# Sixty products of ones set into TensorE's waits, and one turn moved ahead of two products, in a two-layer decoder kernel

## The chip, the core and the metric

The kernel runs on one core of one Trainium2 chip. The metric is the device time of one execution in microseconds (us). The kernel before takes 677.5 us, the median of three runs (676.32, 677.50 and 677.67).

## What is computed

The reference is a decoder of two layers over 1024 tokens of 128 features, with a context of 6404 rows. Each part is added to the running `x`:

```python
x = x + _L0_attn_ref(_layernorm(x, axis=-1), ...)             # local attention over windows of three tokens, both ways
x = x + _L0_xattn_ref(ctx_1024, _layernorm(x, axis=-1), ...)  # attention of 1024 queries to 6404 context rows
x = x + _L0_ffn_ref(_layernorm(x, axis=-1), ...)              # a real product equal to fft, mixing, inverse fft
x = x + _L1_attn_ref(_layernorm(x, axis=-1), ...)             # causal attention, 16 heads
x = x + _L1_xattn_ref(_layernorm(x, axis=-1), ctx_1024, ...)  # a second attention to the context
x = x + _L1_ffn_ref(_layernorm(x, axis=-1), ...)              # 8 experts of width 512, the best 2 of each token, and a shared one
return x
```

## The kernel before

The program is written engine by engine. Each engine runs its list of instructions strictly in the written order, and semaphores (`wait_ge`, `then_inc`) tie the lists together. Tokens lie in 8 tiles of 128; a "quarter" is two tiles. TensorE (PE) writes to eight PSUM banks, `PS[:, bank, :]`. An ordinary product of float32 operands leaves two records in the trace, a turn (transpose) or a product of 16-bit operands leaves one.

The stages in the order of time are these. **The head** (`opening_pe` and its partners on the other engines) computes the local attention in three chunks of 342 tokens. For the first chunk, `local_sums(pe, 0)` (L383) adds the exponentials, VectorE (DVE) inverts them (L390), ScalarE (ACT) repeats them (L395), `local_spread(pe, 0)` (L401) spreads them, DVE divides (L424), and `join(pe, 0)` (L449 to L451) projects the result; next on PE are the scores of the third chunk (L360), which DVE reduces (L367). Then `early_turn(pe, 3, 0)` (L467) turns two tiles, ACT keeps them (L477), and `early_fold(pe, 0)` (L507 to L511) makes the queries of the cross attention.

**The first cross attention** goes over 26 blocks of context for each of four quarters: scores on PE (L942 to L944), a copy by ACT (L1029), maxima by DVE (L1051, L1054). In its opening, PE also turns lots of the context (L176), whose results DVE copies to `CT` (L183).

**Between the attentions** (`glue_pe`) the last quarter is turned (`turn`, L1236), projected (`project_out`, L1248 and L1249), normalized and mixed (`mix`, L1405 and L1406), and projected for the causal attention (`project_rows`, L1375). Each turn waits for ACT's normalized tiles (L1316) or for the turn before it to be kept (L1241).

**The gate.** After the causal attention and the second cross attention the experts begin (`expert_pe`). The last quarter is normalized by ACT (L2118), turned by `expert_turn(pe, 3)` (L2128), kept twice by ACT (`expert_keep`, L2133 and L2134), and its low part is computed by DVE (L2138); `gate` (L2199) and `shared` (L2205) are products with the tokens. DVE then computes the rounding rests of the experts' hidden values (L2409, L2412) and the two best experts of each token in one long list, which ends in the rests (the second L2412) that the products of `output(0, 1)` (from L2224) wait for.

One function exists already for unused products. `keep_clock(pe, bank, count)` (L561 to L564) multiplies ones by ones into a PSUM bank that nobody reads:

```python
pe.matmul(PS[:, bank, 0:2 * P], ONES16[:, 0:P], ONES16[:, :], start=True, stop=True)
```

The kernel before calls it twice at the start, with 48 and with 6 products.

Of the kernel before, what the change touches and what calls it, by code (L numbers as in the profile page):

```python
# [13 lines left out]
P = 128  # L14
# [34 lines left out]
def decoder_kernel(nc, a, out):  # L49


    with ExitStack() as ctx:
# [7 lines left out]
        PS = ctx.enter_context(nc.psum_tensor("PS", [P, 8, HALF], F32))  # L60
# [236 lines left out]
        at = KT * P  # L297
# [29 lines left out]
        def project(pe, n):  # L327
            i, c = PIECES[n]
            own = piece_tokens(c)
            pe.wait_ge(s_gk, 1 if c == 0 else 2)  # L330
            earlier = [m for m in range(n) if PIECE_BANK[m] == PIECE_BANK[n]]
            if earlier:
                pe.wait_ge(s_lq, earlier[-1] + 1)
            w = ("L0_attn_Wq", "L0_attn_Wk", "L0_attn_Wv")[i]
            pe.matmul(PS[:, PIECE_BANK[n], 0:own.stop - own.start], W[w], XT[:, own], start=True, stop=True).then_inc(s_lp, 1)
# [222 lines left out]

        ONES16 = ONES[:, :].bitcast(F16)

        def keep_clock(pe, bank, count):  # L561

            for _ in range(count):
                pe.matmul(PS[:, bank, 0:2 * P], ONES16[:, 0:P], ONES16[:, :], start=True, stop=True)  # L564

        def opening_pe(pe):
            pe.wait_ge(s_const, 5)
            keep_clock(pe, 0, WARM)
            pe.wait_ge(s_sq, 16)
            opening_turn(pe, 0)  # L570
            project(pe, 0)
            project(pe, 1)
            keep_clock(pe, 0, WARM // 8)
            opening_turn(pe, 1)
            local_scores(pe, 0)
            for n in range(2, 7):
                project(pe, n)
            local_scores(pe, 1)
            project(pe, 7)
            local_sums(pe, 0)  # L580
            local_spread(pe, 0)
            project(pe, 8)
            join(pe, 0)
            local_scores(pe, 2)
            local_sums(pe, 1)
            matrices(pe)
            turn_lots(pe, range(0, 1))
            early_turn(pe, 2, 0)
            local_sums(pe, 2)
            local_out(pe, 0)  # L590
            local_spread(pe, 1)
            local_turn_back(pe, 0)
            join(pe, 1)
            local_spread(pe, 2)
            mixing_matrix(pe)
            turn_lots(pe, range(1, 2))
            early_turn(pe, 3, 0)
            early_fold(pe, 0)

        def opening_act(act):  # L600
            act.wait_ge(s_const, 5)
# [796 lines left out]
        def glue_pe(pe):  # L1398
            def mix(q):
                pe.wait_ge(s_gk, TURN_ORDER.index((2, q)) + 1)  # L1400
                pe.wait_ge(s_gb, q + 1)
                pe.wait_ge(s_gc, QUARTERS if q == 1 else 3)
                for t in of(q):
                    o = in_bank(mix_bank(q), q, t)
                    pe.matmul(o, XT[:, t * P:(t + 1) * P], MIX[:, :], start=True, stop=False)  # L1405
                    mm = pe.matmul(o, ident[:, :], X[:, t, :], start=False, stop=True)  # L1406
                mm.then_inc(s_gl, 1)

            turn(pe, 1, 3)
            project_out(pe, 3)  # L1410
            turn(pe, 2, 0)
            turn(pe, 2, 1)
            mix(0)
            turn(pe, 2, 2)
            mix(1)
            mix(2)
            turn(pe, 3, 0)
            turn(pe, 3, 1)
            pe.wait_ge(s_cw, 6)
            project_rows(pe, 0)  # L1420
            project_rows(pe, 1)
            turn(pe, 2, 3)
            project_rows(pe, 2)
            mix(3)
            project_rows(pe, 3)
            project_rows(pe, 4)
            turn(pe, 3, 2)
            project_rows(pe, 5)
            project_rows(pe, 6)
            turn(pe, 3, 3)  # L1430
            project_rows(pe, 7)
# [764 lines left out]
        def expert_pe(pe):  # L2196
            def gate(tiles):
                for t in tiles:
                    mm = pe.matmul(PS[:, GATE_BANK, t * EXPERTS:(t + 1) * EXPERTS], XE[:, t * P:(t + 1) * P], GW,  # L2199
                                   start=True, stop=True)  # L2200
                return mm

            def shared(tiles):
                for t in tiles:
                    mm = pe.matmul(PS[:, SHARED_BANK[t // HT], (t % HT) * P:(t % HT + 1) * P], XE[:, t * P:(t + 1) * P],  # L2205
                                   W["L1_ffn_shared_W"][:, :], start=True, stop=True)
                return mm

            def turn_combination():
                pe.wait_ge(s_gch, 21)  # L2210
                for t in range(TT):
                    mm = pe.transpose(PS[0:EXPERTS, 6 + t // HT, (t % HT) * P:(t % HT + 1) * P], CMB[:, t, :],
                                      ident[:, :])
                mm.then_inc(s_ct, 1)

            def mix_biases():
                pe.wait_ge(s_ctc, 1)
                for t in range(TT):
                    mm = pe.matmul(PS[:, 6 + t // HT, (t % HT) * P:(t % HT + 1) * P],
                                   CMT[0:EXPERTS, t * P:(t + 1) * P], B2[0:EXPERTS, :], start=True, stop=True)  # L2220
                mm.then_inc(s_b2, 1)

            def product(o, high, low, rhs_high, rhs_low, start, stop):
                pe.matmul(o, high, rhs_high, start=start, stop=False)  # L2224
                pe.matmul(o, high, rhs_low, start=False, stop=False)
                return pe.matmul(o, low, rhs_high, start=False, stop=stop)  # L2226

            def hidden(i, k):
                slot, h = k // 2, k % 2
                own = slice(2 * h, 2 * h + 2)  # L2230
                if h == 0:
                    pe.wait_ge(s_wl, 2 * (i * 2 + slot + 1))
                if i == 0 and k < 2:
                    pe.wait_ge(s_xl, 3 if k == 0 else QUARTERS)
                for c in range(HC):
                    if i > 0 or k > 0:
                        pe.wait_ge(s_hh, (i * UPP + k - 1) * HC + c + 1)
                    cols = slice(c * P, (c + 1) * P)
                    high, low = expert_parts(i * 2 + slot)
                    product(PS[:, c, :], high[:, 0, cols], low[:, 0, cols], XP[:, own, 0, :], XP[:, own, 1, :],  # L2240
                            True, True).then_inc(s_h, 1)

            def output(i, k):
                slot, h = k // 2, k % 2
                high, low = expert_parts(i * 2 + slot)
                pe.wait_ge(s_hl, (i * UPP + k + 1) * HC)
                pe.wait_ge(s_hh, (i * UPP + k + 1) * HC)
                if i > 0 or k >= 2:
                    pe.wait_ge(s_acc, (i * UPP + k - 1) * HT)
                else:  # L2250
                    pe.wait_ge(s_sb, 1)
                for t in range(HT):
                    for c in range(HC):
                        cols, mine = slice(c * P, (c + 1) * P), slice(t * P, (t + 1) * P)
                        mm = product(PS[:, out_bank(i, k, t), mine], HH[:, h, c, mine], HL[:, h, c, mine],
                                     high[:, 1, cols], low[:, 1, cols], c == 0, c == HC - 1)
                    mm.then_inc(s_y, 1)

            hidden(0, 0)
            pe.wait_ge(s_gk, TURNS_BEFORE + 3)  # L2260
            shared(range(0, HT))
            pe.wait_ge(s_gw, 48)
            pe.wait_ge(s_fin, QCHUNKS + 3)
            gate(range(0, 3 * QT))
            shared(range(HT, 3 * QT))
            expert_turn(pe, 3)
            pe.wait_ge(s_gk, TURNS_BEFORE + QUARTERS)
            gate(range(3 * QT, TT)).then_inc(s_glog, 1)
            shared(range(3 * QT, TT)).then_inc(s_glog, 1)
            hidden(0, 1)  # L2270
            output(0, 0)
            hidden(0, 2)
            turn_combination()
            output(0, 1)
            mix_biases()
            hidden(0, 3)
            output(0, 2)
            for i in range(1, PAIRS):
                for k in range(UPP):
                    hidden(i, k)  # L2280
                    if k > 0:
                        output(i, k - 1)
                    else:
                        output(i - 1, UPP - 1)
            output(PAIRS - 1, UPP - 1)
# [349 lines left out]
```

## Time and profile before

| | |
|---|---|
| median of three runs | 677.5 us |
| the profiled execution's own time | 674.0 us |
| its span, first to last instruction | 672.0 us |
| busy: PE, DVE, ACT, POOL | 621.8, 557.8, 460.5, 311.1 us |
| mean granted TensorE clock | 0.986 of full speed |

The busy times say that PE works for most of the span, but they are averages over stages that have different limits. A matmul's end is modelled, so a busy PE may still have short pauses. The clock is 1.00 at 2.4 GHz and 0.50 at 1.2 GHz.

### The profile page before, as it was taken

The numbers are of one execution on the slowest core, as the hardware profiler recorded it, in microseconds if no ns is written. First come the engines' busy times: TensorE is split into PE (matmuls) and PEld (weight loads), VectorE is DVE, ScalarE is ACT, GpSimd is POOL, SyncE is SP. The second block draws the span as 40 slices with busy tenths as digits, with TensorE's granted clock in tenths as the row PEclk, the third lists the DMA queues.
The fourth block names the chain that finished last, engine by engine and source line by source line (L and its number), as shares of the span: only waits on it lengthen the run. The fifth ranks groups of instructions, "written<-read, shape, count | busy, mean of one in ns | idle before, by whom it ended". The sixth has DMA issues, their size and how long they took to land. (4 is left out here: it accounts for less than half of the span.)

```text
span 672.0 us, 14777 instructions
## 1 busy us (share of the span) xinstructions
PE 621.8 (93%) x5711; PEld 468.6 (70%) x5711; DVE 557.8 (83%) x1166; ACT 460.5 (69%) x774; POOL 311.1 (46%) x414
## 2 busy tenths in 40 slices
PE   8898899999998878899999998899999999999993
PEld 6777689999988754333332366799999888777773
DVE  5778789999998758998887358999999993888887
ACT  3565788887877464456667657796878897866661
POOL 1576338575566740322210138197888876010001
PEclk9889999999999989999999999999999999899998
DMA  8200000000008001000000021201010000000001
GB/s 265 86 1 1 1 2 1 1 2 1 2 2 251 2 12 45 10 1 1 1 1 0 1 64 33 63 8 28 31 32 3 1 1 2 1 1 2 1 2 31
DMA packets 11100, 16.82 MB, mean 25 GB/s; under 512 B 1548, under 2 KB 8856, under 8 KB 10776
## 3 DMA queue, kind: packets, MB, share of 16 engines
q1 hardware_dynamic: 10888, 15.89, 7.8%
q8 instruction: 45, 0.74, 0.5%
q14 instruction: 23, 0.19, 0.1%
q10 hardware_dynamic: 144, 0.01, 0.0%
HBM read 10.13 MB, written 0.52 MB: 16 GB/s over the span
## 5 line engine op out<-in xcount | busy, mean ns | idle before, releaser
L1009 ACT ACTIVATE BIG<-BIG,PBIAS 128x512 f32<-128x512 f32 x208 | 143.5, 710 | 37.5 <-DVE BIG L1094 37.1
L1054 DVE TENSOR_TENSOR RM<-PS,RM 128x512 f32<-128x512 f32 x192 | 128.0, 676 | 20.8 <-ACT BIG L1029 17.6
L1029 ACT ACTIVATE BIG<-PS 128x512 f32<-128x512 f32 x208 | 120.0, 581 | 29.9 <-PE PS L944 25.6
L1094 DVE TENSOR_TENSOR BIG<-BIG,PS 128x512 f32<-128x512 f32 x200 | 131.6, 677 | 0.0
L920 POOL TENSOR_TENSOR BIG<-BIG 128x512 f16<-128x512 f32 x96 | 111.6, 1164 | 11.1 <-ACT BIG L1014 4.0
L942 PE MATMUL PS<-QH,CT 128*128 128x256 f16 (+1 forms) x408 | 111.9, 274 | 4.5 <-DVE RM L1051 2.2
L944 PE MATMUL PS<-QH,CT 128*128 128x256 f16 (+1 forms) x408 | 111.9, 274 | 0.0
L943 PE MATMUL PS<-QL,CT 128*128 128x256 f16 (+1 forms) x408 | 111.8, 274 | 0.0
L972 PE MATMUL PS<-VN,BIG 128*128 128x129 f32 x832 | 111.7, 277 | 0.0
L1709 ACT ACTIVATE BIG<-PS 128x1024 f32<-128x1024 f32 (+3 forms) x96 | 73.7, 811 | 48.0 <-PE PS L1649 47.8
L972 PEld LDWEIGHTS PS<-VN,BIG 128*128 128x128 f32 x832 | 101.2, 192 | 1.0
L1744 DVE TENSOR_REDUCE MXC<-PS 128x4 f32<-128x512 f32 x144 | 90.3, 685 | 12.5 <-PE PS L1637 12.2
L918 POOL CAST BIG<-BIG 128x512 f16<-128x512 f32 x88 | 54.7, 622 | 72.3 <-ACT BIG L1009 68.6
L960 PE MATMUL PS<-VN,BIG 128*128 128x129 f16 x384 | 70.4, 219 | 8.2 <-POOL BIG L920 8.1
L962 PE MATMUL PS<-VN,BIG 128*128 128x128 f16 x384 | 70.5, 221 | 0.0
L964 PE MATMUL PS<-VN,BIG 128*128 128x129 f16 x384 | 70.2, 218 | 0.0
L2296 ACT ACTIVATE BIG<-PS,AMT 128x512 f32<-128x512 f32 x64 | 42.6, 700 | 27.8 <-PE PS L2226 27.8
L1637 PE MATMUL PS<-BIG 128*128 128x512 f16 x144 | 48.4, 381 | 0.6 <-DVE MXC L1744 0.4
L942 PEld LDWEIGHTS PS<-QH,CT 128*128 128x128 f16 (+1 forms) x408 | 40.1, 98 | 11.5 <-DVE RM L1051 2.5
L1649 PE MATMUL PS<-BIG 128*128 128x512 f16 (+3 forms) x192 | 45.6, 328 | 0.5 <-DVE BIG L1735 0.2
L960 PEld LDWEIGHTS PS<-VN,BIG 128*128 128x128 f16 x384 | 36.9, 96 | 13.2 <-issue 11.8
L943 PEld LDWEIGHTS PS<-QL,CT 128*128 128x128 f16 (+1 forms) x408 | 39.9, 98 | 5.2 <-issue 0.7
(384 smaller groups left out, 1262.4 us busy)
## 6 DMA issues: line engine op xcount, KB each, us to landing
BIG<-BIG SPq DMA_DIRECT2D x2, 2048.0 KB, 8.6
VN<-in_ctx SPq DMA_DIRECT2D x1, 1664.0 KB
VN<-in_ctx SPq DMA_DIRECT2D x1, 1536.0 KB, 9.7
BIG<-in_L_ffn_W SPq DMA_DIRECT2D x6, 256.0 KB, 3.1
XN<-in_L_ffn_W SPq DMA_DIRECT2D x6, 256.0 KB, 2.8
BIG<-BIG SPq DMA_DIRECT2D x32, 32.0 KB, 1.8
XT<-in_L_ffn_W SPq DMA_DIRECT2D x4, 256.0 KB, 3.6
SQUARES<-in_squares SPq DMA_DIRECT2D x1, 960.0 KB, 6.0
```

What stands on the lines that cost most here:

```text
L920: pool.tensor_tensor(low, slot(b), high, ALU.subtract).then_inc(s_pl, 1)
L942: pe.matmul(o, CTH[:, keys], QH[:, qs], start=True, stop=False)
L943: pe.matmul(o, CTH[:, keys], QL[:, qs], start=False, stop=False)
L944: mm = pe.matmul(o, CTL[:, keys], QH[:, qs], start=False, stop=True)
L960: pe.matmul(o, high[:, own], v[:, 0, 0:P + 1], start=False, stop=False, skip_group_check=True)
L972: mm = pe.matmul(PS[:, OUT_BANK[c % 2], t * QW:t * QW + P + 1], slot(b)[:, k * QW + t * P:k * QW + (t + 1) * P], v, start=(j == 0 and k == ...
L1009: act.activation(slot(b), slot(b), ACT.Exp, bias=PBIAS[0:rows_of(chunk(b)[1]), :]).then_inc(s_pr, 1)
L1029: act.activation(slot(b), score_bank(b), ACT.Copy).then_inc(s_scc, 1)
L1054: dve.tensor_tensor(r, score_bank(b), r, ALU.max).then_inc(s_ring, 1)
L1094: dve.tensor_tensor(s2, s2, m.unsqueeze(1).broadcast_to([P, 2, QW]), ALU.subtract).then_inc(s_sub, 1)
L1709: act.activation(PB[:, n % PBS, 2 * pair:2 * pair + 2, 0:width], PS[:, 2 * pair:2 * pair + 2, 0:width], ACT.Exp, scale=float(HD) ** -0.5). ...
L1744: dve.tensor_reduce(MXC[:, maxima_home(lot), t % HT, :, k], PS[:, BANK[j], :].rearrange("p (i q) -> p i q", q=P), AX.X, ALU.max).then_inc( ...
```

## The change

`keep_clock` gets a column to begin at, and is called at ten more places with 4 to 10 products each: twice around the first local sums, twice around the first fold, five times between the attentions, and once at the gate, 60 products in all. At the gate, `expert_turn(pe, 3)` also moves ahead of `shared(range(HT, 3 * QT))`, two products.

```diff
-        def keep_clock(pe, bank, count):
+        def keep_clock(pe, bank, count, at=0):
 
             for _ in range(count):
-                pe.matmul(PS[:, bank, 0:2 * P], ONES16[:, 0:P], ONES16[:, :], start=True, stop=True)
+                pe.matmul(PS[:, bank, at:at + 2 * P], ONES16[:, 0:P], ONES16[:, :], start=True, stop=True)
...
             project(pe, 7)
+            keep_clock(pe, 0, 5)
             local_sums(pe, 0)
+            keep_clock(pe, 0, 9)
             local_spread(pe, 0)
...
             early_turn(pe, 3, 0)
+            keep_clock(pe, 5, 4)
             early_fold(pe, 0)
+            keep_clock(pe, 5, 6)
...
             turn(pe, 1, 3)
+            keep_clock(pe, 7, 4)
             project_out(pe, 3)
             turn(pe, 2, 0)
+            keep_clock(pe, 7, 10)
             turn(pe, 2, 1)
             mix(0)
             turn(pe, 2, 2)
             mix(1)
             mix(2)
+            keep_clock(pe, 7, 5)
             turn(pe, 3, 0)
+            keep_clock(pe, 7, 9)
             turn(pe, 3, 1)
+            keep_clock(pe, 7, 4)
             pe.wait_ge(s_cw, 6)
...
             gate(range(0, 3 * QT))
+            expert_turn(pe, 3)
             shared(range(HT, 3 * QT))
-            expert_turn(pe, 3)
+            keep_clock(pe, GATE_BANK, 4, 2 * P)
             pe.wait_ge(s_gk, TURNS_BEFORE + QUARTERS)
```

On PE, around the first local sums (L383) and the first spread (L401) in the head, the lists differ so (L335 is a projection, `+` marks what is new):

```order
 L335 MATMUL PS<-XT,SQUARES 128x342 [waits local_qkv,norm_turned_kept]
+L564 MATMUL PS<-ONES 128x256 x5
 L383 MATMUL PS<-SQUARES,BIG 114x16 [waits local_qkv,local_exp]
 L383 MATMUL PS<-SQUARES,BIG 114x16 x8
+L564 MATMUL PS<-ONES 128x256 x9
 L401 MATMUL PS<-SQUARES,BIG 128x114 [waits local_recip_repeated]
 L401 MATMUL PS<-SQUARES,BIG 128x114 x2
```

Nothing there changes its place; the ones stand ahead of the two instructions that wait.

On PE, at the last quarter's turn for the experts, before the change (L2199 is the gate, L2205 the shared expert, L2128 the turn, L2224 the first hidden product):

```order
L2199 MATMUL PS<-AMT,BIG 128x8 [waits cross_chunk_finished,gate_loaded]
L2199 MATMUL PS<-AMT,BIG 128x8 x5
L2205 MATMUL PS<-SQUARES,BIG 128x128 x2
L2128 MATMUL PS<-SQUARES,XN 128x128 [waits norm_applied]
L2128 MATMUL PS<-SQUARES,XN 128x128
L2199 MATMUL PS<-AMT,BIG 128x8 [waits norm_turned_kept]
L2199 MATMUL PS<-AMT,BIG 128x8
L2205 MATMUL PS<-SQUARES,BIG 128x128 x2
```

and with it (L2208, L2214 and L2137 are the gate, the shared expert and the turn in the changed file's numbers):

```order
L2208 MATMUL PS<-AMT,BIG 128x8 [waits cross_chunk_finished,gate_loaded]
L2208 MATMUL PS<-AMT,BIG 128x8 x5
L2137 MATMUL PS<-SQUARES,XN 128x128 [waits norm_applied]
L2137 MATMUL PS<-SQUARES,XN 128x128
L2214 MATMUL PS<-SQUARES,BIG 128x128 x2
L564 MATMUL PS<-ONES 128x256 x4
L2208 MATMUL PS<-AMT,BIG 128x8 [waits norm_turned_kept]
L2208 MATMUL PS<-AMT,BIG 128x8
L2214 MATMUL PS<-SQUARES,BIG 128x128 x2
```

The turn passes two products of the shared expert, which now stand, with the four ones, in the wait for the turn to be kept. The lists of the other engines are the same before and after.

## Rows read from the trace of the kernel before

**Rows 1.** The page's slices: granted TensorE clock in tenths, 40 equal slices of the span.

```profile
PEclk9889999999999989999999999999999999899998
```

**Rows 2.** Stretch, its us; busy us (instructions) of PE, PEld, DVE, ACT, POOL; clock; DMA.

```profile
24.59:28.00 3.41, 3.41 (x15) 2.88 (x14) 2.84 (x3) 2.48 (x5) 1.12 (x1) 0.50 0.03 7
45.08:48.49 3.41, 3.41 (x23) 2.67 (x22) 1.86 (x3) 2.32 (x5) 3.41 (x4) 0.50 0.01 2
236.21:239.62 3.41, 3.41 (x18) 3.41 (x17) 1.29 (x7) 0.77 (x2) 1.22 (x4) 0.50 0.00 0
574.14:577.55 3.41, 3.41 (x12) 2.00 (x12) 3.38 (x8) 1.94 (x3) 0.00 (x0) 0.50 0.00 0
```

**Rows 3.** Timeline of the head: start us, us, instruction, count, idle before and releaser.

```profile
10.77 0.82 PE L564 MATMUL PS<-ONES 128*128 128x256 f16 x6
11.43 0.60 PE L284 MATMUL PS<-SQUARES,XN 128*128 128x128 f32 x4
...
20.55 1.94 PE L383 MATMUL PS<-SQUARES,BIG 128*114 128x16 f32 x18 [0.73 <-ACT BIG L342]
...
23.59 0.92 PE L401 MATMUL PS<-SQUARES,BIG 114*128 114x114 f32 x6 [1.10 <-ACT BIG L395]
...
28.09 0.49 DVE L232 BATCH_NORM_STATS2 ST<-PS 128x6 f32<-128x128 f32 x2 [0.62 <-PE PS L451]
...
29.85 1.23 DVE L367 TENSOR_REDUCE BIG<-PS 128x342 f32<-128x1026 f32 x1 [0.78 <-PE PS L360]
```

**Rows 4.** Busy time by stretch: `join` and `mix`, at half clock and at full.

```profile
25.27:27.84 2.57, 2.57 (x13) 2.57 (x13) 2.16 (x2) 2.32 (x5) 1.12 (x1) 0.50 0.01 3
37.25:38.69 1.44, 1.44 (x12) 1.44 (x13) 1.34 (x7) 1.09 (x4) 0.00 (x0) 1.00 0.00 0
236.30:238.01 1.71, 1.71 (x10) 1.71 (x9) 0.00 (x0) 0.38 (x1) 0.84 (x2) 0.50 0.00 0
239.90:240.79 0.89, 0.89 (x10) 0.87 (x8) 0.65 (x4) 0.05 (x1) 0.66 (x2) 1.00 0.00 0
```

**Rows 5.** Timeline of the fold and the opening of the first cross attention.

```profile
42.23 0.70 PE L507 MATMUL PS<-NAT,FOLD 128*128 128x256 f32 x2 [0.47 <-ACT NAT L477]
...
44.34 0.27 PE L942 MATMUL PS<-QH,CT 128*128 128x256 f16 x1 [0.63 <-DVE CB L527]
...
47.29 0.60 ACT L1029 ACTIVATE BIG<-PS 128x512 f32<-128x512 f32 x1 [0.90 <-PE PS L944]
...
51.06 0.61 PE L176 MATMUL PS<-IDH,BIG 128*128 128x128 f16 x8 [0.51 <-DVE CT L183]
```

**Rows 6.** Timeline between the attentions.

```profile
236.02 0.49 PE L1236 MATMUL PS<-SQUARES,XN 128*128 128x128 f32 x2 [1.28 <-ACT XT L1241]
...
238.26 0.50 DVE L1260 BATCH_NORM_STATS2 ST<-PS 128x6 f32<-128x128 f32 x2 [2.09 <-PE PS L1406]
...
243.30 0.44 PE L1236 MATMUL PS<-SQUARES,XN 128*128 128x128 f32 x2 [1.26 <-ACT XN L1316]
```

**Rows 7.** Timeline at the gate.

```profile
571.85 1.24 ACT L2296 ACTIVATE BIG<-PS,AMT 128x512 f32<-128x512 f32 x2
573.39 0.38 ACT L2133 ACTIVATE BIG<-PS 128x256 f32<-128x256 f32 x1 [0.30 <-PE PS L2128]
573.83 0.77 PE L2199 MATMUL PS<-AMT,BIG 128*128 128x8 f32 x4 [0.47 <-ACT BIG L2133]
574.08 0.42 DVE L2138 TENSOR_TENSOR XN<-PS,XN 128x256 f16<-128x256 f32 x1 [2.32 <-ACT XN L2134]
585.49 0.23 PE L2224 MATMUL PS<-BIG 128*128 128x128 f16 x1
```

**Rows 8.** Busy time by stretch: from DVE's L2138 to the end of its second pair of L2412.

```profile
574.08:585.44 11.36, 11.31 (x88) 7.20 (x87) 10.81 (x35) 9.88 (x15) 0.00 (x0) 0.85 0.00 1
```

**Rows 9.** Timeline: two of TensorE's waits outside the change's places.

```profile
84.20 0.28 PE L942 MATMUL PS<-QH,CT 128*128 128x256 f16 x1 [2.22 <-DVE RM L1051]
...
370.75 0.38 PE L1624 MATMUL PS<-IDH,MXP 128*128 128x128 f16 x4 [2.56 <-POOL MXP L1763]
```

## The prediction

> **What bounds the kernel now.** Read the page's slices first [rows 1]: the granted TensorE clock is full in most of the span and dips in a few slices. Then take the dips apart in the busy times by stretch [rows 2]: four stretches inside the work ran at clock 0.50, the 1.2 GHz level, and TensorE had instructions through each of them. Ahead of each lies a passage in which TensorE paused for other engines; the timeline names the pauses with their releasers [rows 3, 5, 6, 7], and TensorE's longest in these rows is 1.28 us. So the change aims at two things: the clock behind those pauses, and at the gate the chain that the last quarter's turn starts. What a stretch at half clock costs cannot be read from its length. It costs what the engine that waits for TensorE waits longer, so after each stretch the reader is to look for the first such wait.
>
> **The ones themselves.** Six of the ones that are already there begin at 10.77 and the next product begins at 11.43 [rows 3], so one takes 0.11 us at full clock. The five ahead of the local sums take 0.55 in a pause of 0.73, and the nine behind them 0.99 in a pause of 1.10 [rows 3]. The four ahead of the fold take 0.44 in 0.47, and the six behind it 0.66 in 0.63 [rows 5]. Between the attentions there are five such pauses, two shown: ten ones take 1.10 in 1.28, nine take 0.99 in 1.26 [rows 6]. The releasers of these pauses run on ACT and DVE and do not wait for the ones, so I cost the ones at nothing but for the overrun behind the fold, 0.03. If the cover were gone, all 60 would cost 6.6 us. No DMA and no other engine's list changes.
>
> **The first stretch, 24.59 to 28.00.** It covers `join`, 12 records that took 2.57 us; the same 12 took 1.44 at full clock later [rows 4]. The difference is 1.13. It lies on the path: behind `join`, DVE waited 0.62 for its last product and then 0.78 for the scores that follow [rows 3], 1.40 together, more than 1.13. What is late next is the softmax of the third chunk, which DVE starts from there. I take 1.1. The bounds are 0, if another engine were late anyway, and half of 3.41, 1.7, if TensorE alone set the pace.
>
> **The second stretch, 45.08 to 48.49.** It covers the first scores of the cross attention. ACT's copy of the second block waited 0.90 for TensorE [rows 5]; beyond that, ACT itself is late. A little later TensorE waits 0.51 for a copy by DVE [rows 5], which stands behind those maxima, so the three engines hold each other and the gain is theirs, not TensorE's alone. I take 0.9, between 0 and 1.7 again.
>
> **The third stretch, 236.21 to 239.62.** The first `mix` took 1.71 for what took 0.89 at full clock [rows 4], and DVE's statistics of it had waited 2.09 for TensorE [rows 6]. The chain then runs through DVE, GpSimd and ACT to the next turn. I take the difference, 0.8, between 0 and 1.7.
>
> **The fourth stretch, 574.14 to 577.55.** Here I take nothing for the clock. TensorE's first product of `output(0, 1)` starts at 585.49, and DVE's list from L2138 to the rests which that product needs ends at 585.44, with DVE busy 10.81 of 11.36 us [rows 7, 8]. A TensorE that is sooner there waits for DVE. The bounds are 0 and 0.3, for the reason that follows.
>
> **The turn.** The move counts because it is the start of that DVE list: L2138 had waited 2.32 us for ACT, and ACT's L2133 had waited 0.30 for the turn [rows 7]. ACT is busy with L2296 until 573.09 (571.85 + 1.24), so sooner than 0.30 it cannot begin. DVE's list moves by 0.30 and with it `output(0, 1)`. The two shared products and the four ones now fill the 0.47 that the gate waits for ACT [rows 7] and may hold its last two products a little; DVE reads those only behind L2138, L2409 and L2412. I take 0.3, between 0 (the list is held by something not shown) and 0.5 (the gate's whole wait).
>
> **The sum.** 1.1 + 0.9 + 0.8 + 0.3 - 0.03 is 3.1. Against the profiled execution's own 674.0 us that is 670.9, with the span at 668.9. The median of the runs shown is 677.5, which is 3.5 above the profiled execution, and no trace shows where the clock fell in those. I therefore do not carry the three clock terms over in full: between all of 2.8 and half of it, 1.4, I take 2.1, and with the turn 2.4. **677.5 - 2.4 = 675.1 us.** What a measurement of this kernel can tell from no change is about 0.2%, 1.36 us, so this is a faster kernel.
>
> The Trainium skill (page "TensorE: Matmul & The Clock Gate", section "HAM oscillation — how this bites in real kernels") puts the cost of throttled time at half of it; by that the four stretches would be worth 6.8 us. The waits in these rows give less, and the rows decide the sum.
>
> **Rivals.**
>
> *The ones do not hold the clock up.* Then only the turn is left: 677.5 - 0.3 = 677.2, no difference that can be told. For it: the pauses filled are short, none in these rows above 1.28, while longer ones stand elsewhere (2.22 and 2.56 [rows 9]) and the clock was in its top tenth in the slices there [rows 1]. Against it: the four stretches at half clock follow passages with exactly these pauses. The Trainium skill (same page, section "Why this matters for your kernels") blames long pauses between bursts for such falls; the stretches here have none, so by it this rival would be the case, and the trace speaks against it. Chance 0.09.
>
> *The falls move.* With 2 to 3 us gone ahead of them, the places at 84.20 and 370.75, with pauses of 2.22 and 2.56 us [rows 9] and no ones, fall to half clock where they did not in this trace. Two falls at the mean of my three terms, 0.9, give back 1.9: 677.0, again within 0.2%. The high clock there in this trace [rows 1] says nothing of the other runs. Chance 0.12.
>
> *TensorE sets the pace through all four stretches.* Each would give back half of 3.41, together 6.8, and the turn 0.3: 670.4. Against it stand ACT's and DVE's parts in the second and fourth [rows 5, 8]. Chance 0.03.
>
> *Slower: the ones run at half clock.* If the clock is already low when they begin, one takes 0.22. The nine behind the local sums then overrun their pause by 0.88, the six behind the fold by 0.69, the ten and the nine between the attentions by 0.92 and 0.72 [rows 3, 5, 6]: 3.2 together, on TensorE's path, since each stands ahead of the product that everybody waits for. That is 677.5 + 3.2 - 0.3 = 680.4, slower by over 0.2% from about two of the four on. The place is real, but in this trace those pauses lie outside the stretches at half clock [rows 2], and the six at 10.77 took 0.11 each. Chance 0.04.
>
> **How the numbers follow.** The forecast has the rest, 0.72, with a range of its own from 673.2 to 676.3. About 0.04 of it lies within 0.2% of 677.5. So faster is 0.72 - 0.04 + 0.03 = 0.71, no difference 0.04 + 0.09 + 0.12 = 0.25, slower 0.04. The range must take in the two rivals that end near 677 and the upper bounds of two clock terms (1.7 instead of 1.1 and 0.9, with all of them carried over, 4.5 in all): 673.0 to 677.2. What is left out is 670.4, 680.4 and the edges, under 0.2 together.
>
> **What would show it.** Right: no stretch at half clock around 25, 45 and 236; `join` at 1.4 us and the first `mix` at 0.9; DVE's waits ahead of L232 and L367 shorter; ACT's L2133 directly behind L2296 and the first product of `output(0, 1)` 0.3 sooner against L2138's own chain; the ones ended before each releaser. Wrong: a half-clock stretch at one of these places in spite of the ones, or new ones at the two waits of [rows 9]; a pause on DVE or ACT that has grown by what TensorE gained; products behind the ones that start later than their releaser. If the time falls by 0.3 alone, the clock terms failed; if it falls by 6 or more, they were too small.

## The result, and the profile after

The change makes the kernel faster: 673.46 us median of 8 runs (672.36 to 674.34), beside 677.2 us for the kernel before in the same comparison (median of 8, 674.73 to 679.19). The ratio is 0.9946 [0.9926, 0.9966], 3.7 us less. The prediction said faster, 675.1 us, range 673.0 to 677.2. The sign and the range held; 2.4 us had been forecast, and 3.7 came.

The profiled execution of the changed kernel took 672.73 us (before 674.0), its span is 670.8, and the page's slices of TensorE and of its clock read:

```profile
PE   8998799999998898899998997899999999999993
PEclk9999999999999999999999999999999999999998
```

Where [rows 1] dip in slices 2, 3, 15 and 35 (counted from 0), every slice but the last stands at 9 now. The busy times by stretch answer to [rows 4], `join` first and the first `mix` second:

```profile
26.07:27.51 1.44, 1.44 (x13) 1.44 (x13) 1.41 (x2) 1.42 (x3) 0.28 (x1) 1.00 0.02 6
234.90:235.79 0.89, 0.89 (x10) 0.89 (x9) 0.00 (x0) 0.38 (x1) 0.89 (x2) 1.00 0.00 0
```

Both take what they took at full clock before, 1.44 and 0.89 instead of 2.57 and 1.71. The timeline of the changed kernel, with the records that answer to [rows 3, 5, 6, 7] (`keep_clock` is still L564, the other lines are up to 10 higher):

```profile
12.36 0.60 PE L284 MATMUL PS<-SQUARES,XN 128*128 128x128 f32 x4
...
20.60 0.71 PE L564 MATMUL PS<-ONES 128*128 128x256 f16 x5
21.49 1.94 PE L383 MATMUL PS<-SQUARES,BIG 128*114 128x16 f32 x18 [0.18 <-ACT BIG L342]
23.28 1.14 PE L564 MATMUL PS<-ONES 128*128 128x256 f16 x9
24.54 0.92 PE L401 MATMUL PS<-SQUARES,BIG 114*128 114x114 f32 x6
...
29.44 1.23 DVE L367 TENSOR_REDUCE BIG<-PS 128x342 f32<-128x1026 f32 x1
...
41.82 0.70 PE L507 MATMUL PS<-NAT,FOLD 128*128 128x256 f32 x2
...
49.66 0.55 PE L176 MATMUL PS<-IDH,BIG 128*128 128x128 f16 x7 [0.52 <-DVE CT L183]
...
233.20 1.25 PE L564 MATMUL PS<-ONES 128*128 128x256 f16 x10
234.65 0.41 PE L1240 MATMUL PS<-SQUARES,XN 128*128 128x128 f32 x2 [0.20 <-ACT XT L1245]
...
240.99 0.44 PE L1240 MATMUL PS<-SQUARES,XN 128*128 128x128 f32 x2 [0.19 <-ACT XN L1320]
...
398.98 1.04 POOL L2038 TENSOR_TENSOR BIG<-BIG,FACTORS 128x512 f32<-128x512 f32 x1 [7.26 <-DMA BIG<-in_L_ffn_W]
...
412.27 1.65 ACT L1962 ACTIVATE XN<-X,NM,RS 128x128 f32<-128x128 f32 x4 [3.47 <-POOL NM L1865]
...
413.97 0.66 PE L1870 MATMUL PS<-SQUARES,XN 128*128 128x128 f32 x4 [2.40 <-ACT XN L1962]
...
571.01 1.24 ACT L2306 ACTIVATE BIG<-PS,AMT 128x512 f32<-128x512 f32 x2
...
572.15 0.38 ACT L2142 ACTIVATE BIG<-PS 128x256 f32<-128x256 f32 x1
...
572.83 0.42 DVE L2147 TENSOR_TENSOR XN<-PS,XN 128x256 f16<-128x256 f32 x1 [1.92 <-ACT XN L2143]
...
584.25 0.23 PE L2233 MATMUL PS<-BIG 128*128 128x128 f16 x1 [1.15 <-DVE BIG L2422]
```

Read it by the distance of each record from the same record before; where the distance changes, time was gained or lost. L284 is 0.93 later than in [rows 3] (12.36 against 11.43): the opening of this execution ran slower, ahead of anything changed (the last section says why). `local_spread` is 0.95 later (24.54 against 23.59). DVE's L367 is 0.41 sooner (29.44 against 29.85), so the first stretch gave **1.36**. L507 is still 0.41 sooner, L176 1.40 (49.66 against 51.06): the second gave **0.99**. L1240 at 240.99 answers to 243.30 [rows 6], 2.31 sooner: the third gave **0.91**. Then ScalarE's L1962 waits 3.47 us for GpSimd, and TensorE behind it 2.40. In the kernel before the same places read:

```profile
399.74 1.04 POOL L2029 TENSOR_TENSOR BIG<-BIG,FACTORS 128x512 f32<-128x512 f32 x1 [5.75 <-DMA BIG<-in_L_ffn_W]
...
413.17 1.65 ACT L1953 ACTIVATE XN<-X,NM,RS 128x128 f32<-128x128 f32 x4 [2.09 <-POOL NM L1856]
...
414.87 0.66 PE L1861 MATMUL PS<-SQUARES,XN 128*128 128x128 f32 x4 [0.62 <-ACT XN L1953]
...
577.57 0.38 PE L2226 MATMUL PS<-XN,BIG 128*128 128x512 f16 x1
```

(The last row is for `e5_gate_ones` below.) At the norm's product the kernel is only 0.90 sooner than before: **1.41 of the 2.31 is given back**, because GpSimd, which splits an expert's weights ahead of the norm's factors in its list, got those weights late and began only 0.76 sooner. At the gate ACT's L2306 is 0.84 sooner than L2296, L2142 follows it without a wait and is 1.24 sooner than L2133 (572.15 against 573.39): the turn gave **0.40**, and the first product of `output(0, 1)` stays at that, 584.25 against 585.49.

### The profile page after: what moved, and what is told of

It is laid out like the page before. It is cut to its first block and busy times, and to the rows that moved or that the text cites. A ratio compares the mean times of both kernels' runs of the same rounds, so it can differ in the third digit from the quotient of the medians.

```text
span 670.8 us, 14897 instructions
## 1 busy us (share of the span) xinstructions
PE 622.8 (93%) x5771; PEld 469.3 (70%) x5771; DVE 557.1 (83%) x1166; ACT 460.6 (69%) x774; POOL 311.6 (46%) x414
## 5 line engine op out<-in xcount | busy, mean ns | idle before, releaser
L2306 ACT ACTIVATE BIG<-PS,AMT 128x512 f32<-128x512 f32 x64 | 42.7, 700 | 27.7 <-PE PS L2235 27.7
```

## The experiments

The theories. **C**, the prediction's: a stretch at half clock costs what the engine that waits for TensorE waits longer, which differs from place to place. **L**: each costs half of its length, 1.7 us. **N**: the ones do nothing, and the turn does all. Later a fourth question came: where the falls of the runs that left no trace stand. Every ratio below is to the kernel before on the same chip. The expectation of `e7_double` counts 61 and 122 products; the calls hold 60 and 120.

**One part alone.** `e1_head` keeps the 24 ones of the head (the first cut mark stands for the other four calls between the attentions):

```diff
-            keep_clock(pe, 7, 4)
...
-            expert_turn(pe, 3)
             shared(range(HT, 3 * QT))
+            expert_turn(pe, 3)
-            keep_clock(pe, GATE_BANK, 4, 2 * P)
```

> Only the 24 ones of the head; the other 36 and the turn are as before. Theory C (a prevented fall gives back what the next engine that waits for TensorE had waited: 1.1 at the first place, 0.9 at the second): 1.5 to 2.2 us faster than before, no stretch at half clock near 25 and 45, falls near 236 to 248 and at 574 as before. Theory L (TensorE sets the pace in every fall, half of 3.4 us each): 3.4 us faster. Theory N (the ones do nothing, the turn does it all): no difference.

674.33 us, 0.9959 [0.9942, 0.9976], 2.8 less: N is out. The interval, 1.6 to 3.9 us, holds C's 1.5 to 2.2 in the main and L's 3.4 as well, so this time does not decide between them. In its profile the clock is at 1.00 in the two places of the head, and between the attentions it is at half for longer than before:

```profile
24.50:28.00 3.50, 3.37 (x25) 2.52 (x23) 2.78 (x6) 2.38 (x5) 0.10 (x1) 1.00 0.01 2
45.00:48.40 3.40, 2.90 (x35) 2.48 (x34) 1.89 (x3) 2.87 (x7) 3.40 (x4) 1.00 0.01 2
232.70:239.53 6.83, 6.26 (x28) 5.89 (x29) 2.81 (x14) 3.33 (x9) 3.25 (x6) 0.50 0.01 2
```

`e2_between` keeps the 32 ones between the attentions:

```diff
-            keep_clock(pe, 0, 5)
...
-            expert_turn(pe, 3)
             shared(range(HT, 3 * QT))
+            expert_turn(pe, 3)
-            keep_clock(pe, GATE_BANK, 4, 2 * P)
```

> Only the 32 ones between the attentions. Theory C: 0.8 to 1.3 us faster, no half clock between 232 and 250, falls near 25 and 45 in place. Theory L: 1.7 us faster. Theory N: no difference.

677.14 us, 1.0008 [0.9988, 1.0029]: no difference, where every theory but N had a gain. The windows of its profile say why:

```profile
23.41:30.24 6.83, 5.72 (x23) 5.05 (x23) 4.36 (x7) 3.84 (x7) 1.19 (x2) 0.50 0.01 4
47.31:50.72 3.41, 3.41 (x24) 2.67 (x22) 1.98 (x3) 2.53 (x6) 3.41 (x4) 0.50 0.01 2
236.00:239.40 3.40, 3.21 (x30) 2.85 (x29) 1.59 (x8) 2.26 (x7) 2.86 (x4) 1.00 0.00 0
371.57:374.98 3.41, 3.19 (x16) 0.98 (x16) 0.69 (x1) 0.17 (x1) 0.60 (x2) 0.50 0.00 0
```

The ones did hold the clock at 236, but the clock fell behind the wait of [rows 9] at 370.75, where TensorE then has work almost throughout: this execution is 1.1 later than the kernel before ahead of it and 2.6 later behind it. In place of the fall at 236, worth 0.91, stands one that cost 1.5. The head's stretch is also twice as long here as in the trace before, and the gate has none.

`e3_turn` moves only the turn, and `e5_gate_ones` adds only the gate's four ones:

```diff
+            keep_clock(pe, GATE_BANK, 4, 2 * P)
             pe.wait_ge(s_gk, TURNS_BEFORE + QUARTERS)
```

> Only the turn moved ahead of the two shared products, no new ones. Theory C: 0.3 us faster, which cannot be told from no difference in the time; in the trace ACT keeps the turn directly behind its second GELU of that group and DVE's wait for it falls from 2.3 to 2.0 us. Theory L: the same 0.3. Theory N: all of the 3.7 us.

> Only the four products of ones at the gate; the experts' turn is back at its old place, and the head's 24 and the glue's 32 products are out. C (a fall costs what an engine waits for at half clock; at the gate VectorE sets the end): no difference, 677, ratio 0.999 to 1.001, and the last product of the gate at the same distance from the first product behind the glue with full clock at 574 as with half. L (each fall costs half of its 3.41 us): 675.3, 1.7 less.

677.06 us, 1.0007 [0.9989, 1.0026], and 677.86 us, 1.0001 [0.9979, 1.0022]: no difference in either, as C has it. In `e3_turn`'s profile ACT's L2133 follows L2296 without a wait, as expected, and DVE's wait behind it is 1.91 us instead of 2.32. The profile has stretches that the one of before does not have, and none at 236:

```profile
84.19:87.60 3.41, 3.33 (x16) 2.40 (x17) 2.96 (x9) 1.09 (x2) 0.95 (x2) 0.50 0.03 7
236.20:239.60 3.40, 2.24 (x20) 2.27 (x21) 2.08 (x11) 1.78 (x5) 2.15 (x4) 1.00 0.00 0
244.61:248.02 3.41, 3.37 (x4) 1.40 (x5) 0.51 (x1) 1.35 (x3) 1.78 (x4) 0.50 0.00 0
374.32:377.73 3.41, 3.41 (x20) 0.89 (x21) 0.00 (x0) 1.64 (x4) 0.63 (x1) 0.50 0.00 0
```

Three of these places are at half clock, and none of the three was edited, so the kernel before can probably fall there too. By the same distances as above, 84.19 cost 1.1, 244.61 1.6 and 374.32 1.5. `e5_gate_ones` fell at 25, 45 and 236 in its profile like the kernel before, but at the gate it held the clock; its window there and its timeline:

```profile
574.13:577.54 3.41, 3.41 (x20) 1.85 (x19) 3.33 (x8) 1.92 (x4) 0.00 (x0) 1.00 0.00 0
```

```profile
576.00 0.38 PE L2226 MATMUL PS<-XN,BIG 128*128 128x512 f16 x1
...
578.14 0.22 PE L2224 MATMUL PS<-BIG 128*128 128x128 f16 x1 [0.47 <-DVE BIG L2338]
...
585.59 0.23 PE L2224 MATMUL PS<-BIG 128*128 128x128 f16 x1 [1.14 <-DVE BIG L2413]
```

TensorE did 20 records in the stretch where it had done 12 [rows 2] and had L2226 done 1.57 sooner (576.00 against 577.57 above), then waited 0.47 and 1.14 for DVE, and `output(0, 1)` began at 585.59 beside 585.49: a fall here costs nothing, and L fails at this place. L's 675.3, a ratio of 0.9975, lies outside the interval too, though barely.

**The two long waits.** `e4_more` is the whole change with 18 ones in each of the waits of [rows 9]; `e11_wait84` and `e12_wait371` have one each:

```diff
                         turn_maxima(c - 1)
+                        if n == 0 and c == 1:
+                            keep_clock(pe, 4, 18)
...
+                    if item[1] == LOTS - 1:
+                        keep_clock(pe, b, 18)
                     pe.wait_ge(s_c1n, 2 * (item[1] + 1))
```

> The whole change and 18 more ones at each of two more waits: behind the first turn of the maxima in the first cross attention (TensorE waits 2.2 us there) and ahead of the last turn of the causal maxima (2.6 us). If falls of the clock still happen at these two places in some runs, as the mean clocks of 0.991 to 0.996 of the changed kernel's runs suggest, then every run shows 0.995 or more and the time is 0.5 to 1.5 us under the changed kernel's, so 4.2 to 5.2 us faster than before (theory C) or 1.5 to 3 us under it (theory L). If they do not happen there, it equals the changed kernel.

> The whole change and 18 ones in the wait at 84.20 alone. The change had 673.46 and with both added places 671.09. If falls there were in some of the timed runs, with the price that TensorE's own work at half clock has: 0.8 to 1.7 less than the change, 671.8 to 672.7. If the whole gain came from the wait at 370.75: 673.5.

> The whole change and 18 ones in the wait at 370.75 alone. If falls there were in some of the timed runs (one profile of a variant had one at 367.7, costing 1.2): 0.8 to 1.7 less than the change, 671.8 to 672.7. If the whole gain came from the wait at 84.20: 673.5.

With both, 671.09 us, 0.9920 [0.9899, 0.9940]; with the first alone 672.36, 0.9943 [0.9923, 0.9963]; with the second alone 672.56, 0.9946 [0.9927, 0.9965]. Each alone cannot be told from the change (0.9946). With both, the intervals still overlap (to 0.9940 and from 0.9926); that all six runs, 670.25 to 671.71, lie below all eight of the change, 672.36 to 674.34, speaks for a gain, though the two were timed in different comparisons. By the medians it is 2.4 us, above C's 0.5 to 1.5 and within L's 1.5 to 3; what else is in it shows in the timeline row of the norm's product, here in the profiles of `e4_more` and `e12_wait371`, neither of which has a fall inside the work:

```profile
412.26 0.66 PE L1874 MATMUL PS<-SQUARES,XN 128*128 128x128 f32 x4 [0.62 <-ACT XN L1966]
```

```profile
414.01 0.66 PE L1872 MATMUL PS<-SQUARES,XN 128*128 128x128 f32 x4 [2.28 <-ACT XN L1964]
```

The one took 670.93 us and the other 672.70. What tells them apart is not the clock but this wait, which the changed kernel has as well (2.40): in these profiles, all without a fall, the wait is also what puts `e4_more` 1.8 us below the change.

**The wait for GpSimd.** `e6_rstd` is the whole change with the norm's factors two pieces of splitting sooner in GpSimd's list, `e9_rstd_before` that edit in the kernel before, `e10_between_rstd` the edit with the 32 ones of `e2_between`, and `e8_all` the edit in `e4_more`:

```diff
-                split_expert(pool, e)
-                if e == 1:
-                    merge_rstd(pool, 1)
+                for w in range(2):
+                    for k in range(3):
+                        split_piece(pool, e, w, k)
+                        if (e, w, k) == (1, 1, 0):
+                            merge_rstd(pool, 1)
```

> The whole change, and on GpSimd merge_rstd(pool,1) ahead of the last two pieces of expert 1's splitting instead of behind them; the work is the same. In the profile of the change ScalarE waited 3.47 us there for GpSimd and TensorE 2.4 us at 414.9, in the other five profiles 0.6. If that wait was particular to the one profiled execution: as the change, 673.5, within 0.2%. If it stands in most of the timed runs: 1.4 to 1.8 less, 671.7 to 672.1.

> The kernel before with GpSimd's order of e6 alone (merge_rstd(pool,1) ahead of the last two pieces of the splitting), no ones, no turn moved. If the wait for that function stands in the kernel before too: 1.5 to 2.3 less, ratio 0.9966 to 0.9978, as e6 was against the change. If it arises only where the work ahead of it has come earlier: no difference, 0.999 to 1.001.

> The 32 products between the attentions with GpSimd's order of e6; head, gate and turn as before. If what those products give was swallowed at 414.9 by that wait: 0.8 to 1.3 below the kernel of e9, ratio to before 0.995 to 0.997. If they gave nothing in the timed runs for another reason (falls at other places): as e9.

> The kernel of e4 (the whole change and 18 ones each in the waits at 84 and 371) with GpSimd's order of e6. If the two edits are independent and the wait at 414.9 is particular to one execution: as e4, 671.1, within 0.2%. If it stands in most runs: 669.3 to 669.7.

In the change it brings 671.14 us, 0.9903 [0.9878, 0.9929], 2.3 below the change's median where 1.4 to 1.8 was expected; in the kernel before 675.56, 0.9995 [0.9976, 1.0013]; with the ones between the attentions 675.72, 0.9989 [0.9972, 1.0006]; in `e4_more` 669.94, 0.9884 [0.9856, 0.9912]. So the order costs the kernel before nothing that can be told, and the changed kernel probably about 2 us (the two intervals, to 0.9929 and from 0.9926, just meet). That those 32 ones gain nothing because of this wait is out: `e10_between_rstd` is as `e9_rstd_before`. The timeline of `e6_rstd`, whose weights came as late as the change's:

```profile
400.16 1.04 POOL L2038 TENSOR_TENSOR BIG<-BIG,FACTORS 128x512 f32<-128x512 f32 x1 [7.42 <-DMA BIG<-in_L_ffn_W]
...
411.45 0.20 POOL L1865 TENSOR_TENSOR NM<-NM,RS 128x4 f32<-128x4 f32 x1
...
413.38 0.66 PE L1870 MATMUL PS<-SQUARES,XN 128*128 128x128 f32 x4 [0.63 <-ACT XN L1962]
```

TensorE's wait is 0.63 instead of 2.40, in spite of a start of the splitting 1.18 later. The same execution had a fall from 367.67 to 371.08, which cost it 1.2. `e8_all` is the fastest of all kernels tried, 6.7 us below the kernel before; by the intervals it can't be told from `e4_more`.

**Twice the ones.** `e7_double` doubles all ten counts (`keep_clock(pe, 0, 10)`, `(pe, 0, 18)` and so on).

> The whole change with every count of ones doubled (122 products instead of 61, at the same places). Theory that the counts fit the waits, so that more is overrun: the runs of ones then last longer than the pauses of [rows 3 to 6] in nine places (20 and 18 small products against 1.28 and 1.26, 18 against 1.10, 12 against 0.63 and so on), by 0.2 to 0.9 us each, with the clock at full; summed where TensorE is what the rest waits for, 2.5 to 4 us slower than the change: 676 to 677.5, about the kernel before. Rival: the products behind the ones wait for VectorE and ScalarE anyway, and the overrun is swallowed there: under 1 us, 673.5 to 674.5.

676.34 us, 0.9983 [0.9963, 1.0003]: 2.9 more than the change (2.5 by the two ratios) and no gain left that can be told, the low end of what overrun was to cost. The intervals, from 0.9963 here and to 0.9966 in the change, just meet; the timeline shows the overrun itself:

```profile
23.33 2.12 PE L564 MATMUL PS<-ONES 128*128 128x256 f16 x18
25.29 0.82 PE L401 MATMUL PS<-SQUARES,BIG 114*128 114x114 f32 x6
...
42.69 0.60 PE L507 MATMUL PS<-NAT,FOLD 128*128 128x256 f32 x2
...
243.02 2.13 PE L564 MATMUL PS<-ONES 128*128 128x256 f16 x18
244.98 0.38 PE L1240 MATMUL PS<-SQUARES,XN 128*128 128x128 f32 x2
```

L401 is 0.75 later than with nine, L507 0.87, L1240 3.99 (240.99 there), 1.2 of it from a fall at 84.37, so 2.8 is overrun. Behind the norm's wait, which is 0.63 here instead of 2.40, 2.7 of the 3.99 are left (416.71 against 413.97).

## Why the prediction was right, and where it was off

**The clock behind the pauses.** Right: the three stretches went, `join` and `mix` took their full-clock times, and each term came near its size, 1.36 for 1.1, 0.99 for 0.9, 0.91 for 0.8. The rival that the ones do not hold the clock is out by `e1_head` and by these rows. The Trainium skill (page "TensorE: Matmul & The Clock Gate", section "Why this matters for your kernels") looks for such falls behind long idle stretches between bursts. By the rows no such stretch is needed: filling pauses of 0.47 to 1.28 us [rows 3, 5, 6] was enough to remove three falls.

**The fourth stretch at nothing, the turn at 0.3.** Right: `e5_gate_ones` gained 1.57 us on TensorE at L2226 and lost it again to DVE; the turn gave 0.40. By itself neither can be told from no change.

**What a fall costs.** The distances say 1.36 + 0.99 + 0.91 + 0 = 3.3 for the four stretches, and between 1.1 and 1.6 at the other places. So L is out in these executions, and with it the mechanism of the rival of 670.4; the times alone do not decide it everywhere, since `e1_head` and `e4_more` leave room for L. By the Trainium skill (page "TensorE: Matmul & The Clock Gate", section "HAM oscillation — how this bites in real kernels") throttled time costs half of its length, an estimate of 6.8 us for the four stretches. The distances make less than half of that.

**The step that missed is the carrying over, 2.1 of 2.8.** It took the runs without a trace for ones in which the three terms are worth less; by the experiments they are worth more. With GpSimd's wait out of the way on both sides, `e6_rstd` at 0.9903 and `e9_rstd_before` at 0.9995, the difference is some 6 us, where the distances and the turn in the traced execution come to 3.7.

A run's mean granted clock counts its half-clock stretches (one of 6.83 us counts twice): profiles with none have 0.996 or 0.997, with one 0.993 or 0.994, with three 0.988, with four 0.985 or 0.986, with five 0.984, about 0.0025 for each. The 75 runs of the kernel before beside these experiments lie at 0.981 to 0.988, three stretches and more, with a median of 0.985; the change's eight lie at 0.991 to 0.996, none to about two, with 0.9925. So by an estimate from these medians it removed about three stretches in the timed runs as well. Between `e9_rstd_before` (median 0.984) and `e6_rstd` (0.9945) it is about four, and the 6 us make some 1.4 us for each when the turn's 0.40 is taken off: an estimate within the 1.1 to 1.6 that stretches at other places cost, and above the traced execution's 3.3 for four. The count does not set the time: the 22 runs at 0.984 have a median of 679.05 us, the 11 at 0.985 one of 674.91, the 15 at 0.986, where the profiled execution stands, 674.84, but the 15 at 0.987, with less time at half clock, 677.04. Where the stretches stand may explain it, since the gate's cost nothing and `e3_turn`'s at 244.61 cost 1.6; which ones stood in which run no trace shows, and a cause other than the clock is not excluded.

**The rival that the falls move was partly so, and given as all or nothing.** In `e2_between` it is most of the story: its runs lie at 0.981 to 0.988, no fewer falls than before, and the profile of `e10_between_rstd`, which has the same ones, also has none at 236 and one at 370.07. In the change it is a remainder: `e6_rstd` and `e11_wait84`, which have its ones and none at 370.75, both fell there in their profiles, for 1.2 to 1.4 us. With ones in both waits all six runs of `e4_more` lie at 0.995 to 0.997.

**What the prediction did not see** is GpSimd's list. It looked past the third stretch for the next wait on DVE, GpSimd and ACT, but not as far as 414, where the norm stands behind the splitting of weights that a DMA brings. There 1.41 us of the gain went in the profiled execution, and by `e6_rstd` probably some 2 us in the timed ones. The terms that were worth more and this wait work against each other, so it is partly luck that the forecast came within 1.6 us of the median.

**The slower rival**, ones that overrun their pauses, has about the price given to it only when the ones last twice as long: 2.8 us of overrun in the profile of `e7_double` where 3.2 was worked out. In the change they ended before their releasers; where a pause is left in the rows shown, it is 0.18 to 0.20 us.

What stays open: why the weights for GpSimd land late in five of the fourteen profiles (idle before the splitting 6.60 to 7.42 us instead of 5.7 to 6.0), and why the timed runs gained more than the distances of the one traced execution. That the head's ones alone gave 2.8 us, beside 2.35 for its two terms in the trace, is within the interval.

## What to carry to other kernels

Short waits of TensorE can cost time behind them as well as in them, here 0.91 to 1.36 us at three places and nothing at a fourth: look for half-clock stretches that follow passages of pauses, fill the pauses with unused products up to the releaser and no further, and price each stretch by the next engine that waits. Fill all passages that can fall, not one of them, since with one passage filled the profile can show a fall at another, and look at every run's mean clock, because one trace shows only one set of places. Where work comes sooner, follow it to the next engine's list that did not: here the order of two functions on GpSimd decided 1.8 us between two profiles without a fall, and probably some 2 us in the timed runs.

## What the runs showed that was not expected

Executions of one and the same program spend different shares of their time at half clock, and their times differ by more than this change is worth: 673.95 to 679.52 us over 75 runs, at mean clocks of 0.981 to 0.988.

The start differs too. The trace's record of the granted clock begins with full clock at 4.11 us in the profile before and at 6.03 in the one after, and the first 40 records of the opening ones, which begin at 1.45 in both, took 5.82 and 6.76 us. TensorE did 17 records from 4.20 to 5.90 us in the one and 9 in the other, in the same 1.70 us of busy time. The first L284, whose weight load stands at 7.87 us in the profile before, came 0.94 later, half of the 1.92 by which full clock began later. It is so in all fourteen profiles: full clock begins between 4.11 and 7.43 us, though the first of the ones always starts at 1.45, and this L284 is later than in the profile before by half of the difference, to 0.04 us. So at this place, where no wait stands between the ones and L284, half clock costs half of its length. The profile before is one of the two in which full clock begins earliest. Up to 1.6 us between executions come from this alone, part of what sets the median before above the profiled execution, and the change does not touch it.

SyncE's third issue for the expert's weights took 0.51 us in the change and 1.77 in `e12_wait371`, and GpSimd's wait for them was long in both.
